# Attention on one core: lead of the maxima, waits of the first products, order on GpSimd, and the table of side products

## The edit

- The maxima run LEAD = 12 steps ahead, not 16; `first` does 12 steps of them.
- The table of side products has other steps: "f" at 1 and 9 (before 0 and 8), "mx" at 4 and 12 (before 2 and 10). All eight query and key products of the next batch lie in group 1, where the last two lay in group 2.
- The semaphore of the stores is one for each half c of the heads. A half is stored as soon as its last product is split, at steps 8 and 14 of group 1, before both at step 3 of group 2. The wait for the landing moves from the store to the load of a unit, and unit 0 of the next batch is loaded at step 5 of group 2.
- The side products of batch 0 wait only for the product whose result they read, not for the one before them.
- GpSimd computes both powers of the first normalisation before it fills the constant rows of `ka`, not after.

```diff
--- before.py
+++ after.py
@@ -1073,6 +1073,7 @@
     NT = T // P
     NQ = 512
     ST = 2 * NT
+    LEAD = 12
     MR = 16
     ULOADS = 2 * (2 * len(runs(Q_SLOTS)) + len(runs(K_SLOTS)))
     MLOADS = 2 * MROWS
@@ -1115,7 +1116,7 @@
         s_full = S("s_full")
         s_free = [S(f"s_free{i}") for i in range(RING)]
         s_hi = S("s_hi")
-        s_scr = S("s_scr")
+        s_scr = [S(f"s_scr{c}") for c in range(DT)]
         s_ld = [S(f"s_ld{g}") for g in range(4)]
         s_mr = [S(f"s_mr{g}") for g in range(4)]
         s_b = S("s_b")
@@ -1137,21 +1138,21 @@
         def side_at(g, t, prev, last):
 
 
-            table = {0: ("f", 1), 8: ("f", 0), 2: ("mx", 1), 10: ("mx", 0)}
+            table = {1: ("f", 1), 9: ("f", 0), 4: ("mx", 1), 12: ("mx", 0)}
             if g == 0 and not prev:
-                del table[0]
+                del table[1]
             if g == 3 and last:
-                del table[10]
+                del table[12]
             if g == 0 and prev:
-                table.update(zip((1, 3, 4, 5), OUT(1)))
+                table.update(zip((2, 3, 5, 6), OUT(1)))
             if g == 3:
-                table.update(zip((9, 11, 12, 13), OUT(0)))
+                table.update(zip((10, 11, 13, 14), OUT(0)))
             if g == 0 and not last:
-                table.update(zip((6, 7, 11, 12, 13, 14), XT + XD))
+                table.update(zip((7, 8, 10, 11, 13, 14), XT + XD))
             if g == 1 and not last:
-                table.update(zip((1, 3, 5, 6, 7, 9, 11, 13), XD[-2:] + QK))
+                table.update(zip((2, 3, 5, 6, 7, 8, 10, 11, 13, 14), XD[-2:] + QK))
             if g == 2 and not last:
-                table.update(zip((1, 3, 4, 5, 6, 7), QK[-2:] + V))
+                table.update(zip((2, 3, 5, 6), V))
             return table.get(t)
 
         ROUND = [(g, bl) for bl, g in ((0, 1), (0, 2), (0, 3), (1, 0), (1, 1), (1, 2), (1, 3), (2, 0))]
@@ -1175,6 +1176,11 @@
                 self.ring = do.ring = Ring()
                 self.ns, self.dns, self.side, self.ready = 0, 0, None, None
                 before = [self.place(task, 0, 0, 0) for task in XT + XD + QK[:4] + V + QK[4:]]
+                tile = {(a.kind, *a.at): a.n for a in before}
+                needs = {"xT": lambda c, f: None, "xd": lambda c, f: tile["xT", DT - 1, f],
+                         "qk": lambda m, c, f: tile["xd", c, f], "v": lambda q: tile["xd", DT - 1, q // 2]}
+                for a in before:
+                    a.after = needs[a.kind](*a.at)
                 do.before(before)
                 first = self.place(("mx", 0), 0, 0, 0)
                 do.first(first)
@@ -1215,6 +1221,9 @@
                     ends = last and g == 3
                     b1, g1 = next_unit(b, g)
                     coming = (b, g, t + 1) if t < ST - 1 else (b1, g1, 0)
+                    ahead = (b, g, t + LEAD) if t + LEAD < ST else (b1, g1, t + LEAD - ST)
+                    if ends and t + LEAD >= ST:
+                        ahead = None
                     tiles = None
                     if not (ends and t == ST - 1):
                         tiles = self.ready = [self.ring.take() for _ in range(2)]
@@ -1231,13 +1240,13 @@
                         a = self.place(task, b, par, g)
                     if tiles:
                         tiles += [self.ring.take() for _ in range(2)]
-                    do.step(b, par, g, t, coming, tiles, done, a, side, not ends, last)
+                    do.step(b, par, g, t, coming, tiles, done, a, side, ahead, last)
 
         block = ctx.enter_context(nc.Block())
 
         @block.sync
         def _(eng):
-            for s in (*s_xr, s_scr, *s_ld, *s_mr, s_xl, *s_st):
+            for s in (*s_xr, *s_scr, *s_ld, *s_mr, s_xl, *s_st):
                 s.open(eng)
 
             def load_rows(b):
@@ -1254,10 +1263,10 @@
                 for m in range(2):
                     for p in range(2):
                         eng.dma_start(scr[m, 8 * c:8 * (c + 1), p, :, :],
-                                      parts[:, m, p, c, :].bitcast(F32)).then_inc(s_scr.sem, 16)
-                eng.wait_ge(s_scr.sem, s_scr.at(128 * b + 64 * (c + 1)))
+                                      parts[:, m, p, c, :].bitcast(F32)).then_inc(s_scr[c].sem, 16)
 
             def load_unit(b, g):
+                eng.wait_ge(s_scr[g // 2].sem, s_scr[g // 2].at(64 * (b + 1)))
                 if not (isinstance(b, int) and b == 0):
                     eng.wait_ge(s_pv.sem, s_pv.at(ST * (unit(b, g) - 3)))
                 for e in range(2):
@@ -1315,9 +1324,9 @@
                             load_unit(b, g + 2)
                         elif g == 3 and not last:
                             load_unit(b + 1, 1)
-                    if a and a.kind == "qk" and a.at[1:] == (DT - 1, 1) and a.at[0] == 1:
-                        for c in range(DT):
-                            store_parts(self.ring, b + 1, c, a.n)
+                    if a and (a.kind, *a.at) in (QK[3], QK[7]):
+                        store_parts(self.ring, b + 1, a.at[1], a.n)
+                    if g == 2 and t == 5 and not last:
                         load_unit(b + 1, 0)
                     if a and a.kind == "u":
                         store_out(self.ring, a)
@@ -1420,7 +1429,7 @@
                     eng.wait_ge(s_row, 8)
 
                 def first(self, a):
-                    for t in range(ST):
+                    for t in range(LEAD):
                         for kh in range(2):
                             for_max(0, 0, t, kh)
                         if t == NT:
@@ -1431,15 +1440,14 @@
                         for_exp(self.ring, b, g, 0, j, n)
 
                 def step(self, b, par, g, t, coming, tiles, done, a, side, ahead, last):
-                    b1, g1 = next_unit(b, g)
                     for j in range(2 if tiles else 0):
                         for_exp(self.ring, *coming, j, tiles[j])
                     if ahead:
-                        for_max(b1, g1, t, 0)
+                        for_max(*ahead, 0)
                     if a:
                         side_product(self.ring, a)
                     if ahead:
-                        for_max(b1, g1, t, 1)
+                        for_max(*ahead, 1)
                     for j in range(2, GH if tiles else 2):
                         for_exp(self.ring, *coming, j, tiles[j])
                     times_v(self.ring, b, par, g, t, done)
@@ -1466,7 +1474,7 @@
                 eng.wait_ge(s_full.sem, s_full.at(ring.full(a.n)))
                 if a.kind == "qk":
                     m, c, f = a.at
-                    eng.wait_ge(s_scr.sem, s_scr.at(128 * a.b))
+                    eng.wait_ge(s_scr[c].sem, s_scr[c].at(64 * a.b))
                     eng.activation(parts[:, m, 0, c, f * 512:(f + 1) * 512], bank[:, :], ACT.Copy,
                                    scale=SCALE).then_inc(s_hi.sem, 1)
                     return
@@ -1611,17 +1619,16 @@
                     pass
 
                 def step(self, b, par, g, t, coming, tiles, done, a, side, ahead, last):
-                    b1, g1 = next_unit(b, g)
                     if ahead:
-                        maximum(b1, g1, t, 0)
+                        maximum(*ahead, 0)
                     if a:
                         side_out(self.ring, a)
                     if ahead:
-                        maximum(b1, g1, t, 1)
+                        maximum(*ahead, 1)
+                        if ahead[2] % NT == NT - 1:
+                            both_halves(ahead[0], ahead[1], ahead[2] // NT)
                     if t % NT == NT - 1:
                         values_out(b, g, t)
-                        if ahead:
-                            both_halves(b1, g1, t // NT)
                     if g == 0 and not last and 2 <= t < 10:
                         f, q = (t - 2) // 4, (t - 2) % 4
                         if q < 2:
@@ -1640,18 +1647,16 @@
             norm.open_pool(eng)
             s_xb.open(eng)
             diagonals.mask_step(eng)
-            eng.wait_ge(diagonals.s_mask, 3)
-            for i, t in enumerate(ka):
-                for e in range(2):
-                    if i or e:
-                        eng.wait_ge(s_row, 2 * i + e)
-                    eng.memset(t[HALF * e + 32:HALF * (e + 1), :, :].bitcast(F32), 1.0).then_inc(s_row, 1)
-
             class Do:
                 def before(self, sides):
-                    eng.wait_ge(s_row, 8)
                     for f in range(2):
                         norm.pow_step(eng, f, 4)
+                    eng.wait_ge(norm.s_pow.sem, norm.s_pow.at(2))
+                    for i, t in enumerate(ka):
+                        for e in range(2):
+                            if i or e:
+                                eng.wait_ge(s_row, 2 * i + e)
+                            eng.memset(t[HALF * e + 32:HALF * (e + 1), :, :].bitcast(F32), 1.0).then_inc(s_row, 1)
 
                 def first(self, a):
                     pass
```

## The program it belongs to

```python
def _L0_attn_ref(x, W_down, tokeys, toqueries, tovalues, W_unify, b_unify):
    xd = (x @ W_down).reshape(b, t, h, s)
    keys = jnp.einsum('bthk,hik->bthi', xd, tokeys) * scale
    queries = jnp.einsum('bthk,hik->bthi', xd, toqueries) * scale
    values = jnp.einsum('bthk,hik->bthi', xd, tovalues)
    dot = jnp.einsum('bqhs,bkhs->bhqk', queries, keys)
    attn = jax.nn.softmax(dot, axis=-1)
    out = jnp.einsum('bhqk,bkhs->bqhs', attn, values).reshape(b, t, e)
    return out @ W_unify + b_unify
...
x = x + 0.5 * ffn(layernorm(x))
x = x + attention(layernorm(x))
x = x + 0.5 * ffn(layernorm(x))
```

## Baseline

| what | before |
|---|---|
| median of 3 executions | 3113.79 us (3112.69 to 3118.69) |
| the profiled execution, time / span | 3127.16 us / 3125.4 us |
| TensorE busy | 2804.5 us (90%) |
| VectorE busy | 2136.0 us (68%) |
| ScalarE busy | 1865.1 us (60%) |
| GpSimd busy | 553.6 us (18%) |
| mean granted TensorE clock | 0.939 |

### Its profile

How to read it: one execution, slowest core, us unless ns; L and a number is a source line. 1 busy time by engine, 2 the same in 40 slices (tenths; PEclk the granted TensorE clock), 3 DMA queues, 4 the chain that set the end, 5 groups by cost and what they waited for, 6 DMA issues and landing times. The chain is left out here.

```text
span 3125.4 us, 53454 instructions
## 1 busy us (share of the span) xinstructions
PE 2804.5 (90%) x17263; PEld 1677.0 (54%) x17263; DVE 2136.0 (68%) x3460; ACT 1865.1 (60%) x3505; POOL 553.6 (18%) x506
## 2 busy tenths in 40 slices
PE   5999999937989989989989999899899769999987
PEld 3888998822334333333333333343343248889987
DVE  6554456627878878878877878788789275444575
ACT  5444456512767766767756767677677554445564
POOL 3354124420000000000000000000000034431353
PEclk9999999966989999999989989999899979999998
DMA  5211124314133142232232321331411142111242
GB/s 173 55 47 48 46 63 131 93 37 109 26 91 63 35 96 49 58 77 54 80 62 50 87 59 34 89 69 35 95 35 35 39 140 61 54 40 49 79 132 71
DMA packets 161993, 214.47 MB, mean 69 GB/s; under 512 B 26168, under 2 KB 123392, under 8 KB 161792
## 3 DMA queue, kind: packets, MB, share of 16 engines
q1 hardware_dynamic: 153600, 201.39, 25.4%
q0 software_dynamic: 8192, 10.57, 1.1%
HBM read 146.79 MB, written 64.05 MB: 67 GB/s over the span
## 5 line engine op out<-in xcount | busy, mean ns | idle before, releaser
L1527 DVE TENSOR_REDUCE at_mxc<-at_pb 128x2 f32<-128x1024 f32 x1024 | 1222.1, 1220 | 270.5 <-PE at_pb L1346 259.7
L1460 ACT ACTIVATE at_ex<-at_pd 128x512 f32<-128x512 f32 x2048 | 1095.4, 597 | 490.2 <-PE at_pd L1357 482.8
L1357 PE MATMUL at_pd<-at_qa,at_ka 50*128 50x512 f32 x2048 | 574.2, 472 | 80.1 <-DMA at_qa<-at_mparts 65.6
L1357 PEld LDWEIGHTS at_pd<-at_qa,at_ka 50*128 50x128 f32 x2048 | 251.7, 189 | 610.9 <-issue 253.1
L768 DVE TENSOR_TENSOR f_ml_hl<-f_ml_h,f_ml_hh 128x512 fp32r<-128x512 f32 (+1 forms) x384 | 266.7, 696 | 447.4 <-ACT f_ml_hh L844 382.0
L1366 PE MATMUL at_po<-at_ex,at_va 128*32 128x512 f32 x4096 | 559.9, 619 | 0.0
L841 ACT ACTIVATE f_ml_h<-f_ml_pL,b1T 128x512 f32<-128x512 f32 (+1 forms) x384 | 243.9, 635 | 453.0 <-PE f_ml_pL L895 384.0
L1346 PE MATMUL at_pb<-at_ka,at_qa 48*128 48x512 f32 x2048 | 453.2, 460 | 20.2 <-DVE at_mxc L1527 18.8
L910 PE MATMUL f_ml_pA<-f_wh,f_ml_hh 128*128 128x256 f32 (+1 forms) x1408 | 409.8, 291 | 1.1 <-DVE f_ml_hl L768 1.0
L913 PE MATMUL f_ml_pA<-f_wh,f_ml_hl 128*128 128x256 f32 (+1 forms) x1408 | 401.8, 285 | 0.0
L912 PE MATMUL f_ml_pA<-f_wl,f_ml_hh 128*128 128x256 f32 (+1 forms) x1408 | 401.8, 285 | 0.0
(11 more groups left out here) (125 smaller groups left out, 2833.8 us busy)
## 6 DMA issues: line engine op xcount, KB each, us to landing
f_wraw<-in_L_ffn_w SPq DMA_DIRECT2D x128, 256.0 KB, 2.7
at_scr<-at_parts SPq DMA_DIRECT2D x64, 512.0 KB
at_qa<-at_scr SPq DMA_DIRECT2D x128, 128.0 KB, 4.7
at_ka<-at_scr SPq DMA_DIRECT2D x64, 256.0 KB, 4.7
f_ro_xr<-in_L_attn_x SPq DMA_DIRECT2D x16, 512.0 KB, 3.9
f_ml_xr<-in_L_attn_x SPq DMA_DIRECT2D x16, 512.0 KB, 4.2
x<-f_ml_yo SPq DMA_DIRECT2D x16, 512.0 KB, 3.9
at_xr<-x SPq DMA_DIRECT2D x16, 512.0 KB, 4.7
```

What stands on the lines that cost most here:

```text
L1357: eng.matmul(pd[n % RING][:, :], ka[g][rows, p, kt * P:(kt + 1) * P], qa[g][rows, qh, p, :], start=True, stop=True).then_inc(s_full.sem, 1)
L1460: eng.activation(ex[t % 2][:, j, :], pd[n % RING][:, :], ACT.Exp).then_inc(s_free[n % RING].sem, 1)
L1527: eng.tensor_reduce(mxc[:, t // NT, kh, t % NT::NT], pb[kh][:, :].rearrange("p (e k) -> p e k", e=2), AX.X, ALU.max).then_inc(s_mx.sem, 1)
```

## Timing with the edit

The kernel now needs 3.4% less time.

The kernel after takes 3008.15 us (median of 4 executions, 3005.59 to 3015.55) against 3116.24 us for the kernel before in the same comparison (3112.69 to 3119.01). The ratio is 0.9658, with a 95% interval of 0.9637 to 0.9679: 3.4% faster, 106.5 us of 3113.79 us. The forecast was 3026 us with a range of 3003 to 3060, so the time lies near the lower end of the range.

The account below looks back on a forecast made before the run. The prediction took TensorE to bound attention, busy nearly all the time except for one gap per batch. Its terms, -75 -18 -9 +2 +12, summed to -88 us, giving 3026 us, with 3003 to 3060 in 8 cases of 10.

Parts of the forecast that it names:

- All seven gaps go, -75 us: Between batches, TensorE's seven waits for the maxima's rows vanish; each gap costs 10.7 us with slower steps after it: -75 us.
- The earlier start of the first batch, -18 us: Before the first batch, normalisation's 9.3 us wait for the power goes, and query/key products stop waiting, an estimated 9 more: -18.
- Eight fewer maxima ahead of the first exponential, -9 us: Ahead of the first exponential, maxima fall from 32 to 24, at 1.14 us each: -9 us.
- New waits for the maxima's rows, +12 us: Rows get about 7.5 us from transpose to use; in group 2 their transfer queues behind stores and residual's load: estimated +12.
- Four more steps with maxima at the end, +2 us: At the end of attention, four more steps carry maxima: an estimated +2 us.
- The strongest way to a slower kernel, all 63 transfers late by 1.8 us: Every later transfer of maxima misses its three steps, costing 113 us instead of 12: 3127 us; slower overall given 0.06.

## Afterwards

### Why the prediction held, and which terms were off

The main cause of the gain is a wait in SyncE's program. Once per batch SyncE stored the queries and keys of the next batch, waited for the landing after each half, then issued the loads of the next unit, and only then the small transfer of the maxima's rows that TensorE needed. TensorE stood still for 65.6 us in seven waits, and in each of them its granted clock fell to 0.50, where it stayed for 10 to 24 us. With that wait moved in front of the loads that need it and these loads behind the small transfer, and nothing else of the change, the kernel before became 71.8 us faster (by the ratio; 3050.37 against 3123.03 us). With the eight stores, the wait for them and the loads in one place ahead of the small transfer again, in the kernel after, 83 of its 106.5 us were lost again.

- **All seven gaps go, -75 us: right.** The span from the first to the last exponential fell by 81.4 us; wait and loads moved alone took 76.2 us out of it (1644.1 against 1720.3 us). The forecast put 1.3 us per gap on slower steps behind it, without a cause. The runs showed one, and a somewhat larger cost: the work behind a gap ran at half clock, and without the gaps the stretches from group 2 to group 3 of a batch became 81.4 us shorter for 65.6 us of waits, 2.3 us more per gap. One reading was wrong: the eight stores were not issued together, but the second four only after the landing of the first.
- **The earlier start of the first batch, -18 us: mis-sized, it measured -14.2 us.** By time it was worth 7 to 14 us. The powers did come 9 us earlier and the products ran one behind the other, so that the first store was issued 16 us earlier after the mask. But the fills that had stood in front of the powers now ran beside VectorE's four normalising operations and stretched them from 1.38 to 7.64 us. With the fills begun later still, the start shrank by another 5.0 us. What bounds it now is the way through DRAM: TensorE waits 22.7 us for the loads ahead of the first scores. The Trainium skill, in "SBUF — State Buffer", section "Who interferes with whom", says that VectorE and GpSimd share a pair of ports as an exclusive lock, and that tensor_scalar in a two-port mode is among the operations that take it. The trace agrees: the slowed operations took up to 1.97 us each, about one fill of 1.82 us, while VectorE's own fill of 1.66 us kept its length.
- **Eight fewer maxima ahead of the first exponential, -9 us: right.** The stretch fell from 36.6 to 27.5 us. With the lead alone put back to 16 steps it was 36.6 us again and the kernel 9 us slower, with intervals that overlap.
- **New waits for the maxima's rows, +12 us: this is the step that failed.** No wait of TensorE for them is left, and the wait for the combined maxima is 2.5 us, which was worth nothing: with 16 steps of lead it vanished and the units stayed at 45.3 and 48.9 us. The forecast took the transfer to queue behind the stores' data. It hardly met them: in the batch looked at, the data of the second four stores had moved by 1058.6 us and the transfer in group 2 was issued at 1060.3 us. In every one of the 64 transfers of the kernel after the first packet moved 1.3 us after the first issue. Such queueing does exist: issued right behind the loads, in the kernel before, the first packet moved after 4.2 to 4.8 us. With all eight stores at their old place and no wait behind them the transfer was in time too, but it met only the last 3.5 us of the stores' 24 us.
- **Four more steps with maxima at the end, +2 us:** not separated. The stage from the first to the last exponential holds it.
- **Not foreseen: the f transposes one step later.** They no longer waited for the copy of the value sums, 23.0 us in 47 waits. Put back alone, the waits returned and the kernel was 5 us slower, with intervals that overlap. The stretches of attention at full clock were 19.2 us longer with them. The first groups of the batches and the last unit, in which the clock falls, were 17.2 us shorter, for a reason that stays open.
- **The strongest way to a slower kernel, all 63 transfers late by 1.8 us, did not come:** not one was late, no wait of TensorE for them being left.

The sum was -88 us and the measured change -106.5 us. The largest part of the difference is the 12 us of waits that never came. The rest is not accounted for piece by piece: tried alone, the gaps gave 72 us, the start 7, the lead 9 and the f transposes 5, 93 in all, and the last three are of the size of what the clock does between kernels. That the time lies in the range rests on the gaps, the one large term, which was sized nearly right. In the profiled executions the two feed-forward layers, whose code is the same, took 8.8 us less; the mark at the end of the first one lay between 635 and 641 us in all eight profiled kernels, so some microseconds of any such difference come from no part of the change.

The Trainium skill, in "Perfetto Trace Analysis", section "DMA Instruction — HWDGE (DVE, Sync)", says that the profile's row of a DMA ends when the issuing engine is free, and that the movement of the data is not in it. The trace agrees: with all eight stores issued together and waited for, their rows last 12.0 us in all, and the loads behind the wait start 25.4 us after the first store.

### What to carry to other kernels

Look in the issuing engine's program for what stands between a large transfer and the next small one. A wait for a landing belongs in front of the operation that reads the data, not behind the store, and large loads behind a small transfer that is needed sooner; moved there, with the stores left as late as they were, they gave 72 of 106 us here. When a fill or another long operation of GpSimd is moved off the critical path, look at what VectorE does beside it in its new place. And when a wait is taken out and the time hardly moves, compare stretches at the same granted clock before calling the wait hidden: the short waits here (23 us in 47 waits) cost 19 us at full clock and 5 us in the time. The few long ones (65.6 us in 7 waits) gave 72 us; in each of them the clock had fallen too.

### What the runs showed of the hardware

**TensorE's granted clock fell in every long gap, and now and then while it was busy.** In the kernel before it went from 1.00 to 0.50 in each of the seven gaps of 8.7 to 10.3 us. In the third and the fifth batch of every one of the eight kernels TensorE also stood still for 2.1 to 5.4 us at a time, in one or two waits for nothing that the profile names, with a fall of the clock there. The other six falls of the kernel after between 760 and 2300 us came right behind a wait of 1.03 to 1.13 us, that of the transposes xT for the normalised tokens:

```profile
971.45 0.65 PE L1384 MATMUL at_pd<-ident,at_xn 128*128 128x128 f32 x4 [1.05 <-DVE at_xn L173]
```

This wait comes once per batch, and its step is part of the change: in the kernel before one of the seven was 1.2 us and the other six about 0.2 us each (2.7 us in all), and no fall followed them. The wait is not enough by itself. In the kernel with the eight stores together it is 1.03 to 1.13 us as well, and one fall follows it in seven batches. In the kernel with f at steps 0 and 8 it is 0.84 to 0.95 us, and none does. Around such waits TensorE is busy nearly all the time. Two stretches of the kernel after, the last unit of attention and the first group of one batch (the stretch in us, then busy time and count of PE, PEld, DVE, ACT, POOL, then granted clock, DMA share, GB/s):

```profile
2330.00:2340.00 10.00, 8.64 (x45) 2.30 (x45) 0.28 (x1) 7.25 (x15) 0.00 (x0) 0.89 0.02 3
2340.00:2350.00 10.00, 9.74 (x36) 3.29 (x33) 1.37 (x3) 4.47 (x9) 0.00 (x0) 0.50 0.00 0
2350.00:2360.00 10.00, 9.55 (x45) 3.47 (x43) 0.00 (x0) 7.12 (x14) 0.00 (x0) 0.76 0.00 1
```

```profile
1590.00:1600.00 10.00, 8.36 (x40) 3.13 (x32) 6.87 (x10) 5.21 (x10) 0.00 (x0) 0.68 0.01 2
1600.00:1610.00 10.00, 10.00 (x39) 3.24 (x37) 4.91 (x7) 4.96 (x10) 0.00 (x0) 0.63 0.09 25
```

In the 10 us ahead of 1590 TensorE was busy for 9.96 us. With 16 steps of lead the same last unit ran at full clock:

```profile
2350.00:2360.00 10.00, 8.54 (x48) 2.90 (x52) 1.37 (x3) 7.88 (x16) 0.00 (x0) 1.00 0.00 0
```

A clock of 0.50 is 1.2 GHz, and 1.00 is 2.4 GHz. At half clock TensorE got through 36 matmuls in 10 us, at full clock through 48. From the last copy of maxima to the last exponential the kernel after took 36.9 us and the one with lead 16 took 31.1 us, for the same twelve steps. It is not the lead: with 12 steps of lead and the old start of the first batch it was 31.1 us too. The first group of a batch, in which most of these falls lie, took 58.4 to 69.6 us in the kernel after where the other groups repeat within 0.1 us. In the kernel with the later fills they lie at nearly the same places. They hide differences of 5 to 10 us between kernels, and a part of what a shorter wait gives can be lost to them. Why they follow some of the short waits and not others was not tried, nor what the clock does in the last unit.

**A VectorE operation beside a fill of GpSimd took up to 1.97 us instead of 0.41 us**, about the length of one fill (1.82 us).

**A small transfer met a delay behind large ones on SyncE's queue.** By the packets in the traces its first data moved 1.3 us after its first issue where nothing large was ahead of it, and 4.2 to 4.8 us after it in the seven gaps of the kernel before, where it was issued right behind the loads of a unit.
